# Two-state scans in a bidirectional Mamba kernel, with the carry and the softplus cap on other engines

## The chip, the cores and the metric

One Trainium2 chip, 8 cores, one batch element of x (2048 tokens, 1024 features) per core, the same program on all. The metric is the time on the device of the slowest core in microseconds. The profile is of one execution, on the core with the longest span.

## The reference, cut to what matters

```python
xn = layernorm(x)
def mamba(x, ...):                       # D_INNER 2048, D_STATE 16, chunk-free in the reference
    u, z = split(x @ win.T)
    u = silu(causal_conv4(u) + bconv)
    dt, B, C = split(u @ wx.T)           # 64, 16, 16 columns
    delta = softplus(dt @ wdt.T + bdt)
    h_t = exp(delta_t * A) * h_(t-1) + delta_t * u_t * B_t     # 16 states per channel
    y = (sum over states of h_t * C_t) + u * Dp
    return (y * silu(z)) @ wout.T
s = concat(mamba_f(xn), flip(mamba_b(flip(xn)))) @ wproj.T + bproj
g = silu(ffn(xn))                        # weights quantized to -1, 0, 1 from their mean size
out = x + s * g
```

## The kernel before

The main loop has NSTEP = 128 steps: 2 directions x 4 chunks of 512 tokens x 16 blocks of 128 channels. Step s works the 16 states of one block in one chunk, in four slots (g = 0 to 3) of four states each; G = 4s + g. Each engine gets its instructions in the order in which this loop writes them out by hand, and runs them strictly in that order; `b.wait` puts a semaphore wait in front of the next instruction of that engine, unless an earlier one covers it.

What a slot computes: ScalarE writes exp(delta * A) of each state into PSUM (`exp_dA`, L586; banks 0 to 2 in a ring, so that exponential i waits for scan i - 3). GpSimd writes delta * u * B into hb (`dbu_half`, L574, two states at a time, one to two groups ahead; it waits for the c_mul of the slot). VectorE scans in place in hb, one state of 512 columns at a time (`scan`, L602); its initial value is 0.0 in the first chunk of a direction and a column of hcar in the others. `h_carry` (L615 on GpSimd in slot 3, L618 on ScalarE otherwise) copies the last column of the four states into hcar for the next chunk. VectorE multiplies the four states by C (`c_mul`, L627), and TensorE adds them up in bank YB with an identity matrix (`y_acc`, L648). `gate` (L657) multiplies the sum by silu(z).

What else the slots hold, for later steps. Slot 0: delta's matmul of step s + 2 (`delta_mm`, L532, bank MC), its Exp on ScalarE (L539), the cap of the result on GpSimd (`delta_cap`, L543), the u projection of step s + 19 (`u_mm`, eight matmuls of L371, bank MU), and the gate of step s - 1. Slot 1: the z projection of s + 1 (`z_mm`, bank MZ), then `u_evac` (L400) and the Ln of softplus (`delta_ln`, L548). Slot 2: the convolution (`conv_mm`, L421 and L431, bank MC); at the end of a chunk the projection to dt, B and C (`dbc_mm`, L499, bank MU, and `dbc_evac`, L509). Slot 3: the two Silus, `u_silu` (L445) and `z_silu` (L456), with a table load before and after. At the start of the next step's slot 0 stands du = delta * u (`du_mul`, L554).

Background work fills TensorE at the end of every slot (`background`): first 64 units of eight matmuls that fold wout and wproj (L832, copied out by L841), then per chunk 32 units of the first FFN layer (L856, Relu by L865) and 8 x 4 parts of the second (L879, Silu by L891), at last the output products (L942, L953, L961, L969). The copy of a wp or first-layer unit is run on ScalarE in the following slot, ahead of everything else after the four exponentials (`act_evacs`). In the first 52 steps or so ScalarE also reads and quantizes the FFN weights (`act_stream`: L687, L712, L721), 3 or 4 passes a step.

## Time and profile before

| | |
|---|---|
| three runs | 3460.06, 3460.74, 3446.85 us; median 3460.06 |
| the profiled execution | 3442.55 us; span 3441.0 us on its slowest core (3425.6 to 3441.0) |
| mean granted TensorE clock | 0.860 on both dies |
| busy, share of span | VectorE 94%, ScalarE 72%, GpSimd 70%, TensorE matmul 68% |
| chain that ended last | VectorE 50%, issue 15%, ScalarE 15%, TensorE 10%, GpSimd 7%, DMA 2% |

Busy shares are means over a span whose phases differ: start (to about 100 us), the first steps, the wp units (330 to 760 us), FFN layers up to about 2760 us, then the output products. The duration of a row is that of one instruction as recorded; two instructions in a row on one engine overlap by some 0.1 us in the records, so the distance from start to start is shorter than the duration.

### The profile page before, as it was taken

The numbers are of one execution on the slowest core, as the hardware profiler recorded it, in microseconds if no ns is written. First come the engines' busy times: TensorE is split into PE (matmuls) and PEld (weight loads), VectorE is DVE, ScalarE is ACT, GpSimd is POOL, SyncE is SP. The second block draws the span as 40 slices with busy tenths as digits, with TensorE's granted clock in tenths as the row PEclk, the third lists the DMA queues.
The fourth block names the chain that finished last, engine by engine and source line by source line (L and its number), as shares of the span: only waits on it lengthen the run. The fifth ranks groups of instructions, "written<-read, shape, count | busy, mean of one in ns | idle before, by whom it ended". The sixth has DMA issues, their size and how long they took to land.

```text
span 3441.0 us, 38942 instructions; the slowest of 8 cores (3425.6 to 3441.0 us)
## 1 busy us (share of the span) xinstructions
PE 2327.8 (68%) x9124; PEld 897.0 (26%) x9124; DVE 3234.5 (94%) x2999; ACT 2467.2 (72%) x3852; POOL 2406.0 (70%) x1385
## 2 busy tenths in 40 slices
PE   6456776677645566567777777777777777767665
PEld 2112222222211222222222222222222222222222
DVE  4789998999889999999999999999999999999997
ACT  4567887999777888877777777677776665556562
POOL 1568876777667777787767777777777766666772
PEclk9667998998877788889999999989989898888887
DMA  9557867754443446533243333322232343544323
GB/s 209 153 118 162 167 142 155 143 147 134 142 139 98 119 120 145 163 97 96 80 131 96 98 88 97 115 84 75 83 121 75 99 128 107 180 138 135 123 69 99
DMA packets 329922, 418.90 MB, mean 122 GB/s; under 512 B 76000, under 2 KB 250720, under 8 KB 318432
## 3 DMA queue, kind: packets, MB, share of 16 engines
q1 hardware_dynamic: 301728, 381.11, 37.5%
q0 software_dynamic: 26960, 34.91, 7.6%
q8 instruction: 78, 1.28, 0.1%
q14 instruction: 148, 1.21, 0.1%
q10 hardware_dynamic: 1008, 0.40, 0.1%
HBM read 374.42 MB, written 76.81 MB: 131 GB/s over the span
## 4 chain that ended last, share of the span: by engine, by line
DVE 50%; issue 15%; ACT 15%; PE 10%; POOL 7%; DMA 2%; DVEq 0%; ACTq 0%; POOLq 0%; SPq 0%
DVE hb L602 36%; DVE hb L627 12%; ACT ps L586 8%; POOL hb L574 6%; PE ps L648 3%; PE ps L371 2%; DMA wx<-wx_sl_f 1%; ACT hcar L618 1%; DVE yb L657 1%; PE ps L879 1%; ACT L445 1%; PE ps L499 1%; PE ps L1044 1%; PE ps L942 1%; DMA arena<-w2t_sl 1%
## 5 line engine op out<-in xcount | busy, mean ns | idle before, releaser
L574 POOL TENSOR_TENSOR hb<-du,Bsl 128x1024 bf16<-128x1024 bf16 x1024 | 2153.0, 2122 | 773.2 <-DVE hb L627 726.1
L602 DVE TENSOR_TENSOR_SCAN hb<-ps,hcar,hb 128x512 bf16<-128x512 f32 x1536 | 1857.1, 1262 | 52.8 <-ACT ps L586 52.7
L586 ACT ACTIVATE ps<-delta,A_sb 128x512 f32<-128x512 bf16 x2048 | 1380.2, 687 | 581.4 <-DVE hb L602 575.5
L648 PE MATMUL ps<-hb,ident 128*128 128x512 bf16 x2048 | 637.8, 442 | 955.3 <-DVE hb L627 955.1
L627 DVE TENSOR_TENSOR hb<-hb,Csl 128x2048 bf16<-128x2048 bf16 x512 | 642.8, 1256 | 16.9 <-POOL hcar L615 8.2
L602 DVE TENSOR_TENSOR_SCAN hb<-ps,hb 128x512 bf16<-128x512 f32 x512 | 587.5, 1200 | 39.9 <-ACT ps L586 39.7
L371 PE MATMUL ps<-xn,win 128*128 128x512 bf16 x1920 | 566.9, 449 | 0.7 <-ACT xn L291 0.7
L648 PEld LDWEIGHTS ps<-hb,ident 128*128 128x128 bf16 x2048 | 183.6, 104 | 1352.8 <-issue 1251.9
L879 PE MATMUL ps<-big,slab 128*128 128x512 bf16 x1024 | 278.0, 420 | 34.2 <-ACT ev L891 34.2
L371 PEld LDWEIGHTS ps<-xn,win 128*128 128x128 bf16 x1920 | 206.3, 112 | 319.6 <-issue 181.8
L856 PE MATMUL ps<-xn,slab 128*128 128x512 bf16 x1024 | 262.1, 402 | 4.7 <-ACT ev L891 4.7
L942 PE MATMUL ps<-big,slab 128*128 128x512 bf16 x768 | 188.1, 399 | 6.3 <-DVE arena L969 6.3
L586 ACT ACT_TABLE_LOAD x127 | 162.9, 1283 | 3.7 <-DVE hb L602 1.4
L543 POOL TENSOR_SCALAR spe<-spe 128x512 bf16<-128x512 bf16 x128 | 149.4, 1167 | 13.2 <-ACT spe L539 2.7
L879 PEld LDWEIGHTS ps<-big,slab 128*128 128x128 bf16 x1024 | 105.0, 106 | 184.4 <-issue 91.5
L445 ACT ACT_TABLE_LOAD x110 | 141.1, 1283 | 2.2 <-PE ps L421 0.2
L856 PEld LDWEIGHTS ps<-xn,slab 128*128 128x128 bf16 x1024 | 103.8, 103 | 142.1 <-issue 38.5
L421 PE MATMUL ps<-uraw,diagc 128*128 128x512 bf16 x448 | 135.7, 417 | 0.0
L832 PE MATMUL ps<-big,slab 128*128 128x512 bf16 x512 | 127.5, 394 | 0.4 <-DVE gacc L700 0.4
L539 ACT ACTIVATE spe<-ps,cb 128x512 bf16<-128x512 f32 x128 | 87.4, 683 | 47.3 <-PE ps L532 45.9
L618 ACT ACTIVATE hcar<-hb 128x4 f32<-128x4 bf16 x288 | 59.7, 207 | 83.1 <-DVE hb L602 80.2
L942 PEld LDWEIGHTS ps<-big,slab 128*128 128x128 bf16 x768 | 77.2, 102 | 108.3 <-issue 30.1
(86 smaller groups left out, 1708.8 us busy)
## 6 DMA issues: line engine op xcount, KB each, us to landing
win<-winq SPq DMA_DIRECT2D x176, 256.0 KB, 2.9
arena<-w1t_sl SPq DMA_DIRECT2D x64, 512.0 KB, 5.9
slab<-w1q SPq DMA_DIRECT2D x32, 1024.0 KB, 5.0
arena<-w2t_sl SPq DMA_DIRECT2D x64, 512.0 KB, 4.9
slab<-w2q SPq DMA_DIRECT2D x32, 1024.0 KB, 5.6
slab<-wp_scr SPq DMA_DIRECT2D x24, 1024.0 KB, 5.3
winq<-win SPq DMA_DIRECT2D x64, 256.0 KB, 3.3
Bsl<-bc_scr SPq DMA_DIRECT2D x32, 512.0 KB, 6.3
```

The costliest lines, as they stand in the source:

```text
L371: e.matmul(out=o, lhsT=w, rhs=r, start=st, stop=sp),
L421: e.matmul(out=o, lhsT=w, rhs=i, start=st, stop=sp),
L445: e.activation(out=o, in_=i, func=AF.Silu, bias=bc), sA)
L543: sp_c[s] = b.op("gpsimd", lambda e: e.tensor_scalar(out=spe[:], in0=spe[:], scalar1=SPCAP, scalar2=0.0, op0=ALU.min, op1=ALU.max), sP)
L574: e.tensor_mul(out=o, in0=a1, in1=Bsl[:, (q % 5) * 2048 + h_ * 1024: (q % 5) * 2048 + (h_ + 1) * 1024] .rearrange("p (n t) -> p n t", n=2) ...
L586: a=A_sb[:, col:col + 1]: e.activation(out=o, in_=d, func=AF.Exp, scale=a), sA)
L602: scan_v[i] = b.op("vector", lambda e, h=h, a=a, ini=ini: e.tensor_tensor_scan(out=h, data0=a, data1=h, initial=ini, op0=ALU.mult, op1=ALU ...
L627: e.tensor_mul(out=o, in0=o, in1=i), sV)
L648: e.matmul(out=bank(YB), lhsT=ident[:], rhs=r, start=False, stop=sp), sPE if n == GN - 1 else None)
L856: r=xn_sl(k, c * TC, TC): e.matmul(out=bank(MB), lhsT=w, rhs=r, start=(k == 0), stop=(k == NKD - 1)),
L879: e.matmul(out=bank(MB), lhsT=w, rhs=r, start=st, stop=sp),
L942: e.matmul(out=bank(bk), lhsT=w, rhs=r, start=st, stop=sp),
```

## The change

A scan now takes two states, 1024 columns, in one instruction, with initial value 0.0. So that the second state does not continue the first, the factor at the first token of each state is zero: those columns of banks 0 to 3 are set to zero once for each direction (at G = 0 and G = 256), and the exponentials then write only the other 511 columns. The exponentials form a ring of two pairs in four banks; a pair waits for the scan of the pair two before it. What the factor at the first token would have carried over is added to the data: GpSimd computes A * delta at the first token for all 16 states (`fix_a`, slot 0, for step s + 1), ScalarE takes its exponential (`fix_b`, end of slot 0), GpSimd multiplies it by hcar (`fix_c`, slot 1), and adds it to the first columns of eight states at a time (`fix_add`, in slot 3 for the first half of step s + 1, in slot 1 for the second half of step s). This is done in the steps that have a carry.

Softplus: the cap on GpSimd is gone. ScalarE first writes relu(25 - (x + bias)) in place in PSUM, and then exp(25 - that), so Exp sees at most 25.

Bank MZ is gone, since the exponentials take four banks. u and z share MU: z moves from slot 1 to slot 2. dbc_mm moves from slot 2 to slot 1 and into MC. In the last steps delta uses MU, and the output products MB and MC.

```diff
-SPCAP = 72004899337.0
+SPCAP = 25.0
...
-        YB, MU, MZ, MC, MB = 3, 4, 5, 6, 7
+        YB, MU, MC, MB = 4, 5, 6, 7
...
-        for i_, v_ in enumerate((1e-5, MAGIC, -MAGIC)):
+        for i_, v_ in enumerate((1e-5, MAGIC, -MAGIC, SPCAP, 0.0, 0.0)):
...
-        def z_mm(s):
-            z_pe[s] = proj_mm("z", s, MZ)
+        def z_mm(s, bk=MU):
+            z_pe[s] = proj_mm("z", s, bk)
...
+        def dl_bank(s):
+            return MC if s <= NSTEP - LEAD + 2 else MU
...
-            b.wait("scalar", dl_pe[s], dl_rdy.get(s - 1), t_cst)
-            sp_e[s] = emptied[bk] = b.op("scalar", lambda e, i=bank(bk),
-                bc=cb[:, half * 32 + NET + et:half * 32 + NET + et + 1]:
-                e.activation(out=spe[:], in_=i, func=AF.Exp, bias=bc), sA)
-
-        def delta_cap(s):
-            b.wait("gpsimd", sp_e[s])
-            sp_c[s] = b.op("gpsimd", lambda e: e.tensor_scalar(out=spe[:], in0=spe[:],
-                           scalar1=SPCAP, scalar2=0.0, op0=ALU.min, op1=ALU.max), sP)
+            bk = dl_bank(s)
+            b.wait("scalar", dl_pe[s], dl_rdy.get(s - 1), t_cst, t_cb2)
+            tok = b.op("scalar", lambda e, i=bank(bk),
+                       bc=cb2[:, half * NET + et:half * NET + et + 1]:
+                       e.activation(out=i, in_=i, func=AF.Relu, scale=-1.0, bias=bc), sA)
+            b.wait("scalar", tok)
+            sp_e[s] = emptied[bk] = b.op("scalar", lambda e, i=bank(bk):
+                e.activation(out=spe[:], in_=i, func=AF.Exp, scale=-1.0, bias=cst[:, 3:4]), sA)
...
         def exp_dA(G, n):
...
-            b.wait("scalar", dl_rdy[s], scan_v[i - 3] if i >= 3 else emptied.get(i))
+            pi = 2 * G + n // 2
+            bk = 2 * (pi % 2) + n % 2
+            b.wait("scalar", dl_rdy[s], scan_v[pi - 2] if pi >= 2 else emptied.get(bk))
+            if G in (0, NSTEP * NG // 2) and n % 2 == 0:
+                z0 = first(s) + bk * TC
+                b.wait("scalar", t_cs, emptied.get(bk + 1) if pi < 2 else None)
+                b.op("scalar", lambda e, o=ps[:, z0:z0 + TC + 1:TC]: e.activation(
+                    out=o, in_=cst[:, 4:6], func=AF.Copy))
+            lo = 1 if fwd else 0
...
-            exp_a[i] = b.op("scalar", lambda e, o=bank(i % 3), d=dl_sl(s),
+            exp_a[i] = b.op("scalar", lambda e, o=bank(bk)[:, lo:lo + TC - 1],
+                            d=dl_sl(s)[:, lo:lo + TC - 1],
...
+        def fix_a(s):
+            j, et, fwd, c, half = info(s)
+            col, t0 = half * 256 + et * NS, first(s)
+            b.wait("gpsimd", dl_rdy[s], fix_t.get((s - 2, 1)), t_A)
+            fixa_t[s] = b.op("gpsimd", lambda e, o=acar_sl(s), a=A_sb[:, col:col + NS],
+                             d=dl_sl(s)[:, t0:t0 + 1].broadcast_to([P, NS]):
+                             e.tensor_mul(out=o, in0=a, in1=d), sP)
+
+        def fix_b(s):
+            b.wait("scalar", fixa_t[s])
+            fixb_t[s] = b.op("scalar", lambda e, o=acar_sl(s): e.activation(
+                out=o, in_=o, func=AF.Exp), sA)
+
+        def fix_c(s):
+            j, et, fwd, c, half = info(s)
+            b.wait("gpsimd", fixb_t[s], *[hcar_a[(s - NET) * NG + g] for g in range(NG)])
+            fixc_t[s] = b.op("gpsimd", lambda e, o=acar_sl(s),
+                             h=hcar[:, et * NS:(et + 1) * NS]:
+                             e.tensor_mul(out=o, in0=o, in1=h), sP)
+
+        def fix_add(s, h_):
+            t0 = first(s)
+            o = hb[:, 4096 * h_ + t0:4096 * h_ + t0 + 7 * TC + 1:TC]
+            b.wait("gpsimd", fixc_t[s], dbu_t[s * NG + 2 * h_ + 1], dbu_t[s * NG + 2 * h_])
+            fix_t[(s, h_)] = b.op("gpsimd", lambda e, o=o, a=acar_sl(s, h_):
+                                  e.tensor_add(out=o, in0=o, in1=a), sP)
+
+        def scan(G, p_):
             s, g = divmod(G, NG)
-            i = G * GN + n
-            b.wait("vector", exp_a[i], dbu_t[G])
-            h = hb_sl(G)[:, n * TC:(n + 1) * TC]
-            a = bank(i % 3)
-            ini = 0.0 if j % NCH == 0 else hcar[:, col:col + 1]
+            fwd = info(s)[2]
+            pi = 2 * G + p_
+            b.wait("vector", exp_a[2 * pi + 1], dbu_h[pi],
+                   fix_t[(s, g // 2)] if carried(s) else None)
+            h = hb_sl(G)[:, p_ * 1024:(p_ + 1) * 1024]
+            a = ps[:, (pi % 2) * 1024:(pi % 2 + 1) * 1024]
...
-                out=h, data0=a, data1=h, initial=ini, op0=ALU.mult, op1=ALU.add), sV)
+                out=h, data0=a, data1=h, initial=0.0, op0=ALU.mult, op1=ALU.add), sV)
...
-                bk = (MB, MU)[dm % 2] if snow[0] > NSTEP - LEAD else MB
+                bk = (MB, MC)[dm % 2] if snow[0] > NSTEP - LEAD else MB
...
-                for H in ((2 * G + 4, 2 * G + 5, 2 * G + 6), (2 * G + 5, 2 * G + 6),
-                          (2 * G + 5, 2 * G + 6), (2 * G + 5,))[g]:
-                    dbu_half(H, G - 1)
-                exp_dA(G, 2)
-                scan(G, 1)
+                if g == 0 and carried(s + 1):
+                    fix_a(s + 1)
+                elif g == 1 and carried(s + 1):
+                    fix_c(s + 1)
+                dbu_half(2 * G + (4 if g == 0 else 5), G - 1)
+                if g == 1 and carried(s):
+                    fix_add(s, 1)
+                if g == 0:
+                    dbu_half(2 * G + 5, G - 1)
+                if g != 3:
+                    dbu_half(2 * G + 6, G - 1)
+                elif carried(s + 1):
+                    fix_add(s + 1, 0)
...
                 elif g == 1:
-                    if s + 1 < NSTEP:
-                        z_mm(s + 1)
+                    if jd is not None:
+                        dbc_mm(jd, MC)
                     for a in us[1:]:
                         u_mm(a, MB)
                 elif g == 2:
+                    if s + 1 < NSTEP:
+                        z_mm(s + 1)
                     for a in us[:1]:
                         conv_mm(a)
-                    if jd is not None:
-                        dbc_mm(jd, MU)
                     for a in us[1:]:
                         conv_mm(a, MB)
+                exp_dA(G, 2)
                 exp_dA(G, 3)
-                scan(G, 2)
-                scan(G, 3)
+                scan(G, 1)
...
                 if g == 0:
                     if s + 2 < NSTEP:
                         delta_exp(s + 2)
-                        delta_cap(s + 2)
+                    if carried(s + 1):
+                        fix_b(s + 1)
                 elif g == 1:
...
                     if s + 2 < NSTEP:
                         delta_ln(s + 2)
-                elif g == 2:
                     if jd is not None:
-                        dbc_evac(jd, MU)
-                else:
+                        dbc_evac(jd, MC)
+                elif g == 3:
...
```

## Rows read from the trace of the kernel before

**Rows 1.** The page: busy us, share of the span and instructions of each engine
```profile
PE 2327.8 (68%) x9124; PEld 897.0 (26%) x9124; DVE 3234.5 (94%) x2999; ACT 2467.2 (72%) x3852; POOL 2406.0 (70%) x1385
```

**Rows 2.** The page's groups on VectorE: count, busy us, mean ns, idle before, releaser
```profile
L602 DVE TENSOR_TENSOR_SCAN hb<-ps,hcar,hb 128x512 bf16<-128x512 f32 x1536 | 1857.1, 1262 | 52.8 <-ACT ps L586 52.7
...
L602 DVE TENSOR_TENSOR_SCAN hb<-ps,hb 128x512 bf16<-128x512 f32 x512 | 587.5, 1200 | 39.9 <-ACT ps L586 39.7
...
L627 DVE TENSOR_TENSOR hb<-hb,Csl 128x2048 bf16<-128x2048 bf16 x512 | 642.8, 1256 | 16.9 <-POOL hcar L615 8.2
```

**Rows 3.** Groups of instructions on ScalarE, same columns
```profile
L539 ACT ACTIVATE spe<-ps,cb 128x512 bf16<-128x512 f32 x128 | 87.4, 683 | 47.3 <-PE ps L532 45.9 <-issue 0.2
...
L865 ACT ACTIVATE big<-ps,bcols_s 128x512 bf16<-128x512 f32 x128 | 85.9, 671 | 6.3 <-PE ps L856 6.3
...
L712 ACT ACTIVATE arena<-arena,cst,gacc 128x1024 f32<-128x1024 f32 x64 | 79.0, 1234 | 0.0
...
L841 ACT ACTIVATE ev<-ps 128x512 bf16<-128x512 f32 x64 | 37.2, 581 | 4.5 <-PE ps L832 3.0 <-DMA wp_scr<-ev 1.5
```

**Rows 4.** Groups of instructions on GpSimd, same columns
```profile
L574 POOL TENSOR_TENSOR hb<-du,Bsl 128x1024 bf16<-128x1024 bf16 x1024 | 2153.0, 2122 | 773.2 <-DVE hb L627 726.1 <-DMA Bsl<-bc_scr 19.2 <-PE ps L832 8.1
...
L543 POOL TENSOR_SCALAR spe<-spe 128x512 bf16<-128x512 bf16 x128 | 149.4, 1167 | 13.2 <-ACT spe L539 2.7
...
L615 POOL CAST hcar<-hb 128x4 f32<-128x4 bf16 x96 | 21.7, 226 | 119.4 <-DVE hb L602 119.4
```

**Rows 5.** Timeline, slots 1 to 0 of one step: start, us, engine, instructions [idle before]
```profile
2404.45 1.89 PE L371 MATMUL ps<-xn,win 128*128 128x512 bf16 x8
...
2408.08 1.20 DVE L627 TENSOR_TENSOR hb<-hb,Csl 128x2048 bf16<-128x2048 bf16 x1
...
2409.20 4.79 DVE L602 TENSOR_TENSOR_SCAN hb<-ps,hcar,hb 128x512 bf16<-128x512 f32 x4
...
2409.43 1.02 PE L648 MATMUL ps<-hb,ident 128*128 128x512 bf16 x4 [1.36 <-DVE hb L627]
...
2409.43 4.20 POOL L574 TENSOR_TENSOR hb<-du,Bsl 128x1024 bf16<-128x1024 bf16 x2 [1.22 <-DVE hb L627]
...
2411.23 1.89 PE L856 MATMUL ps<-xn,slab 128*128 128x512 bf16 x8
...
2414.72 0.67 ACT L865 ACTIVATE big<-ps,bcols_s 128x512 bf16<-128x512 f32 x1
...
2415.04 3.62 DVE L602 TENSOR_TENSOR_SCAN hb<-ps,hcar,hb 128x512 bf16<-128x512 f32 x3
...
2418.58 0.39 DVE L554 TENSOR_TENSOR du<-delta,uring 128x512 bf16<-128x512 bf16 x1
...
2419.12 1.23 DVE L627 TENSOR_TENSOR hb<-hb,Csl 128x2048 bf16<-128x2048 bf16 x1
...
2419.20 1.92 ACT L586 ACTIVATE ps<-delta,A_sb 128x512 f32<-128x512 bf16 x3
...
2420.27 2.45 DVE L602 TENSOR_TENSOR_SCAN hb<-ps,hcar,hb 128x512 bf16<-128x512 f32 x2
...
2420.50 1.86 PE L648 MATMUL ps<-hb,ident 128*128 128x512 bf16 x4 [2.49 <-DVE hb L627]
...
2422.29 0.60 PE L532 MATMUL ps<-dbc,wdt 64*128 64x512 bf16 x1
```

**Rows 6.** Busy time by stretch of 6 us: engines, then granted clock, DMA, GB/s
```profile
2418.00:2424.00 6.00, 3.51 (x9) 0.97 (x9) 5.85 (x7) 5.35 (x8) 3.67 (x3) 0.67 0.00 0
```

**Rows 7.** Timeline of VectorE, one product with C
```profile
2987.95 2.94 DVE L627 TENSOR_TENSOR hb<-hb,Csl 128x2048 bf16<-128x2048 bf16 x1
```

**Rows 8.** L554, once a step, in three stretches: duration, first and last start
```profile
L554 DVE TENSOR_TENSOR du<-delta,uring x16: 390/394/402, 977.1 to 1359.0; 128x512 bf16<-128x512 bf16 x16
...
L554 DVE TENSOR_TENSOR du<-delta,uring x16: 391/394/397, 1779.9 to 2145.3; 128x512 bf16<-128x512 bf16 x16
...
L554 DVE TENSOR_TENSOR du<-delta,uring x15: 391/396/406, 2194.9 to 2544.8; 128x512 bf16<-128x512 bf16 x15
```

More of the change, by code:

```diff
@@ L163, in build_program @@
         hcar = sb("hcar", NET * NS, F32)
+        acar = sb("acar", 2 * NS, F32)
         yb = sb("yb", 2 * TC)
@@ L180, in build_program @@
         cst = sb("cst", 16, F32)
+        cb2 = sb("cb2", 2 * NET, F32)
         lnst = sb("lnst", 48 + 32 + 48, F32)
@@ L460, in build_program @@
         dbu_t, cmul_v = {}, {}
-        dl_pe, sp_e, sp_c, dl_rdy = {}, {}, {}, {}
+        dl_pe, sp_e, dl_rdy = {}, {}, {}
+        fixa_t, fixb_t, fixc_t, fix_t = {}, {}, {}, {}
         wx_pe = [None]
@@ L577, in dbu_half, with first @@
                              .rearrange("p (n t) -> p n t", n=2)), sP)
+        dbu_h = {}
+        def first(s):
+            return 0 if info(s)[2] else TC - 1
         def exp_dA(G, n):
@@ L584, in exp_dA, with acar_sl @@
+            lo = 1 if fwd else 0
             col = half * 256 + et * NS + g * GN + n
-            exp_a[i] = b.op("scalar", lambda e, o=bank(i % 3), d=dl_sl(s),
+            exp_a[i] = b.op("scalar", lambda e, o=bank(bk)[:, lo:lo + TC - 1],
+                            d=dl_sl(s)[:, lo:lo + TC - 1],
                             a=A_sb[:, col:col + 1]: e.activation(
                                 out=o, in_=d, func=AF.Exp, scale=a), sA)
-        def scan(G, n):
-            s, g = divmod(G, NG)
-            j, et, fwd, c, half = info(s)
-            i = G * GN + n
-            b.wait("vector", exp_a[i], dbu_t[G])
-            h = hb_sl(G)[:, n * TC:(n + 1) * TC]
-            a = bank(i % 3)
-            col = et * NS + g * GN + n
-            ini = 0.0 if j % NCH == 0 else hcar[:, col:col + 1]
-            if j % NCH:
-                b.wait("vector", hcar_a[G - NET * NG])
+        def acar_sl(s, h_=None):
+            o = (s % 2) * NS
+            return acar[:, o:o + NS] if h_ is None else acar[:, o + 8 * h_:o + 8 * h_ + 8]
@@ new lines, in carried @@
+        def carried(s):
+            return s < NSTEP and info(s)[0] % NCH != 0
+        def fix_a(s):
[5 more added lines that the diff above has]
+                             e.tensor_mul(out=o, in0=a, in1=d), sP)
@@ L613, in h_carry @@
             if g == NG - 1:
-                b.wait("gpsimd", scan_v[G * GN + GN - 1])
+                b.wait("gpsimd", scan_v[2 * G + 1])
                 hcar_a[G] = b.op("gpsimd", lambda e: e.tensor_copy(out=dst, in_=src), sP)
             else:
-                b.wait("scalar", scan_v[G * GN + GN - 1])
+                b.wait("scalar", scan_v[2 * G + 1])
                 hcar_a[G] = b.op("scalar", lambda e: e.activation(out=dst, in_=src,
@@ L623, in c_mul @@
             q = s // NET * NG + g
-            b.wait("vector", scan_v[G * GN + GN - 1], hcar_a.get(G), t_C[q])
+            b.wait("vector", scan_v[2 * G + 1], hcar_a.get(G), t_C[q])
             cmul_v[G] = b.op("vector", lambda e, o=hb_sl(G),
@@ L1076, in build_program @@
                    scalar2=None, op0=ALU.mult), sV)
+        b.wait("vector", t_cst)
+        t_cb2 = b.op("vector", lambda e: e.tensor_scalar(
+            out=cb2[:].rearrange("p (h k) -> p h k", h=2),
+            in0=cb[:].rearrange("p (h k) -> p h k", h=2)[:, :, NET:2 * NET], scalar1=-1.0,
+            scalar2=SPCAP, op0=ALU.mult, op1=ALU.add), sV)
         nd = 4
         for a in range(NET):
-            u_mm(a, (MU, MZ)[a % 2])
+            u_mm(a, (MU, 3)[a % 2])
             u_evac(a)
```

25 lines of the change are left out of this document (13 added, 12 removed).

## The prediction

> **What bounds the kernel now.** I read four views. The page's busy row comes first [rows 1]: VectorE works 94% of the span, GpSimd 70%, ScalarE 72%, so VectorE is the engine to cost, and the others can only matter by when they deliver. Its groups [rows 2] say what it does: 2048 scans of 512 columns (2445 us together) and 512 products with C (643 us). The idle columns of the same rows say how rarely it waits: 92.7 us in front of scans, nearly all of it for the exponentials of L586, in 2048 scans. Then one step's order of work [rows 5]. In slot 2 (the 4 scans that begin at 2409.20) every engine but VectorE has slack: the feed-forward matmuls of L856 end at 2413.12, and ScalarE comes for them at 2414.72. But ScalarE's chain in slot 3 has next to none: from 2414.72 it runs without a pause up to and into the three exponentials of 2419.20, the second of which is out at 2420.5, and the scan that needs the first of them starts at 2420.27. The last view is the period of a step: 24.99 us with a carry (third row), 25.46 us while ScalarE also quantizes (first), 24.36 us without carry (second) [rows 8]. There are 128 steps of four slots, 96 with a carry, 32 (the first chunk of each direction) without.
>
> The profiled execution took 3442.55 us with a span of 3441.0 us. The sum below is made against it; the median of the runs, 3460.06, lies 17.5 us above, which I add at the end. A measurement of this kernel can tell 0.5% (17 us) from no change.
>
> **VectorE, the gain.** In [rows 5] three scans with a carry pointer take from 2415.04 to the next operation at 2418.58: 1.18 us each, start to start. The one without pointer is recorded 62 ns shorter (1262 and 1200) [rows 2], so 1.12. For a scan of 1024 columns the trace has no row. Bounds: if nothing of the fixed part is shared, a pair costs 2 x 1.12 = 2.24 (the pointer is gone for all); if a start costs all that a 512 product has over its columns, less. The product with C (2048 columns, 1.15 us start to start from 2419.12 to 2420.27) and du (512 columns, 2418.58 to 2419.12 with a wait inside) leave about 0.06 us of fixed cost, so I take 2.19, and 2.13 to 2.24 as ends. A carried step saves 8 x (2.36 - 2.19) = 1.36 us, times 96 = 131 us; an uncarried one 8 x 0.05 = 0.4, times 32 = 13 us. The Trainium skill (DVE: opcode table, instruction layouts, handler registers and perf-mode slots, section 6, Feedback) says that the built-in scan runs at half throughput; by that rule the columns themselves cost the same in one long scan as in two short ones, and only the fixed part of one start is saved; the sum would be the same.
>
> **GpSimd: what leaves and what comes.** The cap leaves (128 x 1.17 us = 149 us [rows 4]). In come, per carried step, fix_a, fix_c and two fix_add: 4 x 96 = 384 small operations. Nearest row: the 128x4 cast of L615, 226 ns [rows 4]. I take 0.25 us and 0.1 us more for fix_add, which waits for the product in front of it on its own engine (ends: 0.2 and 0.6). In busy time that is about even. The order matters, though. A product with C and a GpSimd product exclude one another: the one at 2987.95 took 2.94 us instead of 1.2 [rows 7]. The Trainium skill (SBUF — State Buffer, section "SBUF: two separate sides") gives the reason: VectorE with two SBUF inputs and GpSimd take an exclusive lock on shared ports for the whole instruction; the trace agrees. The code lets GpSimd start after a c_mul, 0.22 us behind; two dB·u halves take 4.2 us, and before the change they fit below 4 scans (4.72 us). Now they lie below two pairs (4.38): 0.05 us of lock wait in slot 2. With fix_add between them in slot 1 it is 4.22 + 0.35 + 0.22 against 4.38, 0.4 us; in slot 3 fix_add stands behind a half when du_mul wants the ports, 0.3 us. That is 0.75 us a carried step where nothing else holds VectorE, some 60 steps, 45 us. Against it stands what is lost there now, 512 x (1256 - 1200 ns) = 29 us (the mean [rows 2] against an undisturbed one, 2408.08 [rows 5]), mostly from the cap in slot 1, which goes.
>
> **ScalarE, slot 0.** Relu (a second pass, 0.69 as L539 [rows 3]) lies ahead of the Exp, which waits for it (0.1), and fix_b adds 0.2: one microsecond between the arrival of delta's matmul and the exponentials of slot 1. Those are now wanted in pairs, and earlier: at 2 x 2.19 + 0.58 (gate) = 4.96 us after the slot's first scan begins, where there were 5.3 for the first and 6.5 for the second. Delta's matmul ends 2.6 us after that scan when TensorE is at its lower clock (2422.29 + 0.60 against 2420.27 [rows 5]). Without quantizing that gives 2.65 + 0.7 + 0.8 + 0.2 + 1.3 = 5.6, late by 0.6 in the steps at the lower clock; with one quantizing pass (L712, 1.23 recorded [rows 3], 1.1 start to start) 1.0 to 1.9 late. About 45 steps quantize (192 passes by the code, 64 of them L712 [rows 3], 3 or 4 a step). They already lose some 0.5 us a step to ScalarE (25.46 against 24.99) [rows 8], so I charge 0.6 us x 45 = 27 us more. The Ln that waited for GpSimd's cap no longer does; it waited off the path, worth nothing.
>
> **TensorE to ScalarE, slots 2 and 3: the term that decides.** z's eight matmuls move from slot 1 to slot 2, in front of conv and of the background unit (wp or first FFN layer: 64 + 128 units [rows 3], one a slot, 48 steps). And the c_mul that releases TensorE's work of a slot now stands behind a pair instead of one scan: one scan, 1.2 us, later against the slot's end. Slot 2 after the change, from the end of c_mul at the upper clock: 0.15 until y_acc starts, y_acc and conv 1.80 (2409.43 to 2411.23), z 1.7 (eight like those of 2404.45, 1.89 recorded), the unit 1.89: 5.5 us. ScalarE comes for the unit after the slot's last scan (2.19 later), h_carry and two exponentials (1.5 together): at 3.7. It waits 1.75 us in front of the table load, and since its chain in slot 3 has no slack (2420.5 against 2420.27) [rows 5], VectorE waits as long: 48 x 1.7 = 82 us. What is hidden behind that: the lock wait of slot 3.
>
> **The clock.** At the step's turn the granted clock of a 6 us stretch falls today to 0.67 [rows 6], that is, part of it at 1.2 instead of 2.4 GHz, after TensorE had stood idle for 2.49 us (at 2420.50) [rows 5], and four matmuls take 1.86 instead of 1.02. After the change slot 1 holds only y_acc and a unit (2.6 us), and then nothing for 3.1 us until slot 2's c_mul. I expect the dip to move there in most steps, just where the chain is tight: half of slot 2's work, some 2.5 us, at half speed adds 1.5 us (ends 0 and 3.4). In the 48 steps that is 0.8 x 72 = 58 us; in 24 steps of the second FFN layer, where its Silu follows the same unit, 0.6 us, 14 us.
>
> **Smaller things.** dbc_mm moves one slot earlier; ScalarE waits for it as before, but one pair (2.2) is left to cover it instead of three scans (3.5), and conv (0.9) no longer stands ahead of it: 0.4, taken as 1 us, at 7 chunk ends, 7 us. The bank at 3 and the zero columns cost a few small operations at the start. acar, cb2, bank changes at the end: nothing.
>
> **Sum.** 131 + 13 + 29 gained = 173. Given back: 45 + 27 + 82 + 58 + 14 + 7 = 233. Net 60 us slower: 3442.6 + 60 = 3502.6, and 17.5 more against the median: **3520 us** (+1.7%).
>
> **Rivals.**
> (B) The dip does not move: z, y_acc and conv run at 2.4 GHz. Then 72 us fall out and 12 us are gained: 3448, no change. For it: the trace also shows idle stretches of over 2 us without a fall. Chance 0.15.
> (C) The other side: slot 2's unit is ready when ScalarE comes. It decides at 3.7 us from the end of c_mul; if TensorE gets through in that time (a y_acc that starts earlier, ScalarE later because it carries quantizing over from slot 2), the 82 and 72 us fall, the 27 also halves: 173 - 45 - 14 - 7 = 107 gained, 3353 us. Against it: y_acc is first in TensorE's order and waits for c_mul, and 5.5 stands against 3.7. For it: VectorE's work is surely less, and a few 0.1 us a slot turn the sum. Chance 0.3.
> (D) GpSimd is the bound: a fix operation costs 0.6 us, not 0.25. Then 0.75 becomes 1.8 us a step, on 60 steps 65 us more: 3585. The cast of 0.226 speaks against. Chance 0.07.
> (E) The long scan does not save: a pair stays at 2.24. 40 us less gained: 3560. Chance 0.05.
> My forecast has 0.43.
>
> The lower end of the range, 3350, is (C); the upper, 3600, is the forecast with the dip at its bound in most steps. Below lies part of (C)'s better half, above an even worse dip: 0.1 each. The likeliest case's own range is 3470 to 3600. Faster takes (C) and a little of (B), 0.32; same most of (B), 0.13; slower the rest, 0.55.
>
> **What would show it.** Right: the scan group at 1024 elements near 2.26 us recorded; VectorE's idle time in front of scans on ScalarE's exponentials up from 93 to some 250 us; ScalarE waiting in front of L865 and L841 for TensorE some 100 us, now 11; a granted clock that is low in slot 2. Wrong: if these two waits stay below 30 us, the decisive term falls and the time is near (C); if a pair takes 2.4, (E); if c_mul's mean is above 1.5 us, (D).

## The result, and where the profile of the changed kernel shows the time

The changed kernel takes 3583.49 us (median of four, 3578.36 to 3603.24), the kernel before 3454.58 in the runs beside it. The ratio is 1.0385, 95% interval 1.0337 to 1.0433. That is 129 us slower, and 3520 was forecast. Later ratios are each against runs of the kernel before on the same chip, whose medians there were between 3447 and 3458; where two kernels are compared, the difference of the ratios is turned into us with 3455. Some executions of any of the kernels show the cores of a die at a lower granted clock and run some per cent longer; the medians include them and the ratios leave the worst of them out, so where a median and its ratio disagree (3534.44 and 3555.04 us below), the ratio is what counts.

Busy time first, which answers to [rows 1]:

```profile
PE 2355.6 (66%) x8944; PEld 907.7 (25%) x9124; DVE 3108.7 (87%) x1979; ACT 2481.7 (69%) x4080; POOL 2349.6 (66%) x1641
...
DVE 30%; ACT 25%; PE 22%; issue 17%; POOL 3%; DMA 2%; SPq 0%; ACTq 0%; DVEq 0%; another core or an unknown queue 0%; POOLq 0%
```

The second line is the chain that ended last. VectorE's share of it fell from 50% to 30%, ScalarE's rose from 15% to 25% and TensorE's from 10% to 22%. VectorE's busy time fell by 125.8 us (3234.5 to 3108.7), its idle time rose from 206.5 to 475.5 us, by 269.0; the difference is the 143.2 us by which the span grew (3441.0 to 3584.2). The medians differ by 14 us less. So the gain came, and waits took twice as much back. They stand in VectorE's groups (idle before them at the end of the row), which answer to [rows 2], and in its waits (us in total, times, longest):

```profile
L657 DVE TENSOR_TENSOR_SCAN hb<-ps,hb 128x1024 bf16<-128x1024 f32 x1024 | 2318.1, 2280 | 334.4 <-ACT ps L609 192.4 <-ACT hcar L673 66.7 <-POOL hb L645 55.8
L682 DVE TENSOR_TENSOR hb<-hb,Csl 128x2048 bf16<-128x2048 bf16 x512 | 622.2, 1215 | 33.7 <-POOL hcar L670 28.9 <-POOL acar L625 2.7
...
L561 DVE TENSOR_TENSOR du<-delta,uring 128x512 bf16<-128x512 bf16 x128 | 67.7, 529 | 6.3 <-ACT delta L555 6.3
```

```profile
DVE hb L657 <- ACT ps L609: 192.4, 136, 7.5
...
DVE hb L657 <- ACT hcar L673: 66.7, 13, 8.3
...
DVE hb L657 <- POOL hb L645: 55.8, 79, 6.6
...
DVE hb L657 <- POOL hb L581: 17.0, 7, 2.5
```

Idle time before scans is 334.4 us, where it was 92.7: 259 for ScalarE, the rest for GpSimd. ScalarE's own groups say whom it waited for [rows 3], and GpSimd's what the new operations cost [rows 4]:

```profile
L447 ACT ACT_TABLE_LOAD x110 | 141.1, 1283 | 86.2 <-PE ps L433 68.4 <-PE ps L423 17.0
...
L920 ACT ACTIVATE big<-ps,bcols_s 128x512 bf16<-128x512 f32 x128 | 86.6, 676 | 105.0 <-PE ps L911 105.0
L548 ACT ACTIVATE ps<-ps,cb 128x512 f32<-128x512 f32 x128 | 82.7, 646 | 81.2 <-PE ps L539 81.1
...
L896 ACT ACTIVATE ev<-ps 128x512 bf16<-128x512 f32 x64 | 37.5, 586 | 60.8 <-PE ps L887 51.6 <-DMA wp_scr<-ev 5.3 <-remote 3.9
```

```profile
L645 POOL TENSOR_TENSOR hb<-hb,acar 128x8 bf16<-128x8 bf16 x192 | 46.4, 241 | 28.4 <-POOL hb L581 0.9 <-DVE du L561 0.4
L625 POOL TENSOR_TENSOR acar<-A_sb,delta 128x16 f32<-128x16 f32 x96 | 45.0, 469 | 0.3 <-issue 0.3
L637 POOL TENSOR_TENSOR acar<-acar,hcar 128x16 f32<-128x16 f32 x96 | 22.3, 232 | 1.9 <-ACT acar L629 1.6
```

In front of L920 and L896 (L865 and L841 before) ScalarE waits 165.8 us, where it was 10.8 (156.6 of it for TensorE, where it was 9.3); in front of the table load of u's Silu 86.2. One step in the timeline shows the order of events; it answers to [rows 5]:

```profile
2495.99 2.29 DVE L657 TENSOR_TENSOR_SCAN hb<-ps,hb 128x1024 bf16<-128x1024 f32 x1 [1.98 <-ACT ps L609]
...
2503.16 1.20 DVE L682 TENSOR_TENSOR hb<-hb,Csl 128x2048 bf16<-128x2048 bf16 x1
...
2504.27 2.28 DVE L657 TENSOR_TENSOR_SCAN hb<-ps,hb 128x1024 bf16<-128x1024 f32 x1
...
2504.50 1.86 PE L703 MATMUL ps<-hb,ident 128*128 128x512 bf16 x4 [4.54 <-DVE hb L682]
...
2506.16 2.69 PE L911 MATMUL ps<-xn,slab 128*128 128x512 bf16 x8
...
2506.76 0.23 POOL L645 TENSOR_TENSOR hb<-hb,acar 128x8 bf16<-128x8 bf16 x1
...
2507.09 2.29 DVE L657 TENSOR_TENSOR_SCAN hb<-ps,hb 128x1024 bf16<-128x1024 f32 x1 [0.54 <-POOL hb L645]
...
2510.64 1.02 PE L703 MATMUL ps<-hb,ident 128*128 128x512 bf16 x4 [1.79 <-DVE hb L682]
...
2511.50 1.89 PE L373 MATMUL ps<-xn,win 128*128 128x512 bf16 x8
...
2514.17 1.89 PE L911 MATMUL ps<-xn,slab 128*128 128x512 bf16 x8
...
2516.15 0.69 ACT L920 ACTIVATE big<-ps,bcols_s 128x512 bf16<-128x512 f32 x1 [1.97 <-PE ps L911]
2516.86 1.28 ACT L447 ACT_TABLE_LOAD   x1
...
2520.64 2.52 ACT L609 ACTIVATE ps<-delta,A_sb 128x511 f32<-128x511 bf16 x4
...
2522.04 2.29 DVE L657 TENSOR_TENSOR_SCAN hb<-ps,hb 128x1024 bf16<-128x1024 f32 x1 [1.98 <-ACT ps L609]
```

Slot 2 begins with the product after 2509.3. TensorE works y_acc, z, the convolution and the unit from 2510.64 to 2516.06. ScalarE stands 1.97 us in front of the copy, and 1.98 us are lost by VectorE in front of the next step's first scan, whose exponentials stand behind the two Silus of slot 3. This is the chain that the prediction worked out, with 1.75 us. Sorted by the place of each scan in its step, the trace has 82 waits of this kind in front of a step's first scan, 127 us in all (next to nothing before), without the first three steps. But the granted clock is low in slot 1 here, not in slot 2 (stretches by time, the clock is the third value from the end):

```profile
2504.00:2507.00 3.00, 2.50 (x6) 0.89 (x7) 2.55 (x2) 1.76 (x5) 2.36 (x3) 0.56 0.00 0
2510.00:2516.00 6.00, 5.31 (x26) 2.35 (x27) 6.00 (x5) 2.22 (x5) 4.20 (x2) 1.00 0.18 58
```

Before the 1.86 us of y_acc, slot 1's first work, TensorE had stood idle for 4.54 us: from slot 0's product to slot 1's three pairs of states are scanned now, where it was five single ones, and the first of these pairs (2495.99) came 1.98 us late. z, gone from slot 1, has its place only behind that y_acc. And the scan at 2507.09 waits 0.54 us for fix_add, which stands on GpSimd behind a dB·u half.

### The profile page after: what moved, and what is told of

Read it like the earlier page. It is cut to its first block, busy times and chain, and to the rows that moved or that the text cites. A ratio compares the mean times of both kernels' runs of the same rounds, so it can differ in the third digit from the quotient of the medians.

```text
span 3584.2 us, 37023 instructions; the slowest of 8 cores (3563.2 to 3584.2 us)
## 1 busy us (share of the span) xinstructions
PE 2355.6 (66%) x8944; PEld 907.7 (25%) x9124; DVE 3108.7 (87%) x1979; ACT 2481.7 (69%) x4080; POOL 2349.6 (66%) x1641
## 4 chain that ended last, share of the span: by engine, by line
DVE 30%; ACT 25%; PE 22%; issue 17%; POOL 3%; DMA 2%; SPq 0%; ACTq 0%; DVEq 0%; another core or an unknown queue 0%; POOLq 0%
DVE hb L657 16%; ACT ps L609 14%; DVE hb L682 11%; PE ps L373 6%; PE ps L703 6%; PE ps L997 3%; POOL hb L581 2%; ACT L609 2%; PE ps L423 2%; ACT L447 2%; DVE yb L712 2%; PE ps L911 1%; DMA Bsl<-bc_scr 1%; ACT zb L458 1%; PE ps L502 1%
## 5 line engine op out<-in xcount | busy, mean ns | idle before, releaser
L657 DVE TENSOR_TENSOR_SCAN hb<-ps,hb 128x1024 bf16<-128x1024 f32 x1024 | 2318.1, 2280 | 334.4 <-ACT ps L609 192.4
L609 ACT ACTIVATE ps<-delta,A_sb 128x511 f32<-128x511 bf16 x2048 | 1312.2, 676 | 243.3 <-DVE hb L657 241.3
L703 PE MATMUL ps<-hb,ident 128*128 128x512 bf16 x2000 | 660.7, 461 | 1053.4 <-DVE hb L682 1012.5
L682 DVE TENSOR_TENSOR hb<-hb,Csl 128x2048 bf16<-128x2048 bf16 x512 | 622.2, 1215 | 33.7 <-POOL hcar L670 28.9
L373 PE MATMUL ps<-xn,win 128*128 128x512 bf16 x1874 | 534.5, 433 | 5.6 <-issue 2.6
L934 PE MATMUL ps<-big,slab 128*128 128x512 bf16 x1002 | 275.8, 421 | 12.6 <-ACT ev L946 11.0
L997 PE MATMUL ps<-big,slab 128*128 128x512 bf16 x752 | 203.7, 427 | 8.4 <-DVE arena L1024 7.2
L447 ACT ACT_TABLE_LOAD x110 | 141.1, 1283 | 86.2 <-PE ps L433 68.4
L920 ACT ACTIVATE big<-ps,bcols_s 128x512 bf16<-128x512 f32 x128 | 86.6, 676 | 105.0 <-PE ps L911 105.0
L887 PE MATMUL ps<-big,slab 128*128 128x512 bf16 x500 | 139.4, 425 | 6.7 <-ACT ev L896 5.6
L548 ACT ACTIVATE ps<-ps,cb 128x512 f32<-128x512 f32 x128 | 82.7, 646 | 81.2 <-PE ps L539 81.1
L423 PE MATMUL ps<-uraw,diagc 128*128 128x510 bf16 (+3 forms) x443 | 121.8, 386 | 0.6 <-DVE hb L682 0.2
L402 ACT ACTIVATE uraw<-ps 128x512 bf16<-128x512 f32 x128 | 74.3, 580 | 38.8 <-PE ps L373 38.8
```

What stands on the lines that cost most here:

```text
L373: e.matmul(out=o, lhsT=w, rhs=r, start=st, stop=sp),
L423: e.matmul(out=o, lhsT=w, rhs=i, start=st, stop=sp),
L447: e.activation(out=o, in_=i, func=AF.Silu, bias=bc), sA)
L609: a=A_sb[:, col:col + 1]: e.activation(out=o, in_=d, func=AF.Exp, scale=a), sA)
L657: scan_v[pi] = b.op("vector", lambda e, h=h, a=a: e.tensor_tensor_scan(out=h, data0=a, data1=h, initial=0.0, op0=ALU.mult, op1=ALU.add), sV)
L682: e.tensor_mul(out=o, in0=o, in1=i), sV)
```

## Experiments

**The copy of the late unit.** In slot 3 only, the copies go behind the two Silus.

```diff
-                for f in act_evacs:
-                    f()
-                act_evacs.clear()
+                if g != 3:
+                    for f in act_evacs:
+                        f()
+                    act_evacs.clear()
...
-                    for f in silu_evacs:
+                    for f in act_evacs + silu_evacs:
                         f()
+                    act_evacs.clear()
```

> The changed kernel; in slot 3 ScalarE copies the background unit of slot 2 out after its two Silus instead of ahead of the table load. Theory (ScalarE waits for slot 2's late unit at the head of its slot 3 chain, and VectorE behind it): about 1.3 to 1.9 us less in each of the 48 steps with such units, 60 to 90 us, so some 3500 us against 3583; the wait in front of scans on ScalarE falls from 192 to some 110 us. Rival (the second pass of softplus in slot 0, or GpSimd's carry additions, carry the loss): the same time within 15 us.

Measured: 3510.05 us, ratio 1.0159 (1.0124 to 1.0195), 78 us less than the changed kernel. The wait for the unit has fallen (105.0 to 29.1), but another has grown (85.4 to 118.4 for the table load), and scans wait 147.3 us behind L609, where 192.4 had been and 110 were expected:

```profile
ACT L447 <- PE ps L433: 92.7, 77, 3.2
...
ACT big L920 <- PE ps L911: 29.1, 23, 1.9
ACT L447 <- PE ps L423: 25.7, 17, 3.2
```

The timeline of this kernel shows what is behind it. Where the clock is low in slot 2 (second line; the first is y_acc one slot earlier), y_acc and z take 5.3 us, the convolution comes late, and the next step's first scan waits 2.93 us, more than in the step shown of the changed kernel:

```profile
2448.55 1.02 PE L703 MATMUL ps<-hb,ident 128*128 128x512 bf16 x4 [3.34 <-DVE hb L682]
...
2454.70 1.86 PE L703 MATMUL ps<-hb,ident 128*128 128x512 bf16 x4 [3.40 <-DVE hb L682]
...
2456.36 3.62 PE L373 MATMUL ps<-xn,win 128*128 128x512 bf16 x8
...
2461.29 1.28 ACT L447 ACT_TABLE_LOAD   x1 [3.05 <-PE ps L433]
...
2467.05 2.29 DVE L657 TENSOR_TENSOR_SCAN hb<-ps,hb 128x1024 bf16<-128x1024 f32 x1 [2.93 <-ACT ps L609]
```

So the late unit is a cause, worth 78 us. The lower clock is seen behind what is left of the wait; what it is worth is not shown.

**z back into slot 1**, in bank MC, with the convolution in MU; at the seven chunk ends z stays in slot 2.

```diff
                         dbc_mm(jd, MC)
+                    elif s + 1 < NSTEP:
+                        z_mm(s + 1, z_bank(s))
...
-                    if s + 1 < NSTEP:
-                        z_mm(s + 1)
+                    if jd is not None and s + 1 < NSTEP:
+                        z_mm(s + 1, z_bank(s))
                     for a in us[:1]:
-                        conv_mm(a)
+                        conv_mm(a, MU)
```

> The changed kernel with z's matmuls back in slot 1, in the bank that conv had, and conv in u's bank, so that only z's place differs. Theory: slot 2's unit ends 1.7 us earlier, nearly when ScalarE comes; 60 to 85 us less, like the evacuation put late, plus some for slot 2's end in the second FFN layer; about 3500 us. Rival (z's place is of no matter, the loss is the later c_mul, the Relu or the carry): within 20 us of 3583.

Measured: 3577.63 us, ratio 1.0312 (1.0261 to 1.0363), only 25 us less, with intervals that overlap: the theory missed. In its timeline a step's first scan (at 2509.20) waits only 0.25 us, but the clock is low in slot 1, where z now stands, and the loss is one slot earlier, in front of slot 3's first scan (the last line):

```profile
2517.72 1.87 PE L703 MATMUL ps<-hb,ident 128*128 128x512 bf16 x4 [3.50 <-DVE hb L682]
...
2519.38 3.62 PE L373 MATMUL ps<-xn,win 128*128 128x512 bf16 x8
...
2522.79 2.35 PE L911 MATMUL ps<-xn,slab 128*128 128x512 bf16 x8
...
2525.24 0.69 ACT L920 ACTIVATE big<-ps,bcols_s 128x512 bf16<-128x512 f32 x1 [3.98 <-PE ps L911]
...
2527.22 2.29 DVE L657 TENSOR_TENSOR_SCAN hb<-ps,hb 128x1024 bf16<-128x1024 f32 x1 [1.31 <-ACT ps L609]
```

Here and in the first experiment TensorE had stood idle for 3.4 or 3.5 us, and z's eight matmuls took 3.62; putting z there moves the late unit from slot 2 to slot 1.

**z in slot 2, in the kernel before**, nothing else of the change.

```diff
                 elif g == 1:
-                    if s + 1 < NSTEP:
-                        z_mm(s + 1)
...
                 elif g == 2:
+                    if s + 1 < NSTEP:
+                        z_mm(s + 1)
```

> The kernel before with only z's matmuls moved from slot 1 to slot 2, in its own bank as before. Theory (z's place costs only together with the pairs, since a c_mul behind one scan leaves 4.9 us and the unit then ends about when ScalarE comes): within 15 us of the kernel before, and ScalarE waits in front of L865 and L841 grow from 11 us to at most 60. Rival (z in slot 2 alone makes the loss, by its 1.7 us or by the clock): 50 us or more slower.

Measured: 3502.67 us, ratio 1.0120 (1.0078 to 1.0162), 41 us more, nearer the rival. The dip goes into slot 2 with z (y_acc still takes 1.02 us, z then 3.41), though all scans still have 512 columns:

```profile
2404.57 1.02 PE L648 MATMUL ps<-hb,ident 128*128 128x512 bf16 x4 [3.08 <-DVE hb L627]
...
2405.43 3.41 PE L371 MATMUL ps<-xn,win 128*128 128x512 bf16 x8
...
2411.77 0.69 ACT L865 ACTIVATE big<-ps,bcols_s 128x512 bf16<-128x512 f32 x1 [1.84 <-PE ps L856]
...
2417.06 2.46 DVE L602 TENSOR_TENSOR_SCAN hb<-ps,hcar,hb 128x512 bf16<-128x512 f32 x2 [1.56 <-ACT ps L586]
```

The same kernel with the copy behind the Silus:

> The kernel before with z in slot 2, and slot 3's copy after the Silus. Theory (z in slot 2 costs by the late unit at the head of slot 3's chain, made late by the lower clock): 25 to 40 us less than 3503, back within 15 us of the kernel before. Rival (the loss is u_silu's wait for conv, or the rest of TensorE's work): above 3490.

Measured: 3466.38 us, ratio 1.0028 (0.9997 to 1.0058): some 31 of the 41 us come back, and the interval includes no loss at all. In the traces the first scans of a step wait 64 us with z in slot 2, and 7 with the copy late. So this loss belongs to z's place and the copy's place, not to the long scans.

**The carry.** First without it (`carried` returns False: what one chunk hands to the next is left out).

> The changed kernel without fix_a, fix_b, fix_c and fix_add: the state is not carried from one chunk to the next, so that part of the computation is left out. Theory: only the 0.54 us wait in slot 1 and some 0.3 us of lock and du_mul wait in each of 96 steps go, 50 to 80 us. Rival (GpSimd's carry additions are the main loss): 130 us or more, back at the kernel before.

Measured: 3534.44 us, ratio 1.0171 (1.0125 to 1.0216), 74 us less. Then with all of it, but added for one group of four states at a time, as soon as its two halves are written:

```diff
-                   fix_t[(s, g // 2)] if carried(s) else None)
+                   fix_t[(s, g)] if carried(s) else None)
...
-                if g == 1 and carried(s):
+                if g == 0 and carried(s):
                     fix_add(s, 1)
...
-                elif carried(s + 1):
+                if g == 0 and carried(s):
+                    fix_add(s, 2)
+                elif g == 1 and carried(s):
+                    fix_add(s, 3)
+                elif g == 2 and carried(s + 1):
                     fix_add(s + 1, 0)
```

> The changed kernel with the carry added group by group (four states at a time), each as soon as its data is written, so that no scan waits for a sum that has just been made, and none stands ahead of du_mul in slot 3. Theory: the 0.54 us wait in front of the scan of slot 2 goes, and 0.1 to 0.3 us in slot 3: 30 to 60 us less than 3583, nearly all of what leaving the carry out brought (74). Rival (what costs is GpSimd's time or ScalarE's small exponential): within 15 us of the changed kernel.

Measured: 3555.04 us, ratio 1.0184 (1.0142 to 1.0226), 69 us less, all but 5 of what leaving the carry out gave, with 192 more small operations. The cost lay in when the scans get the sum, not in the work.

**The cap.** The softplus as before, cap on GpSimd:

> The changed kernel with the softplus of before: one Exp on ScalarE, the cap on GpSimd at the end of slot 0's work, where GpSimd now stands idle for 3.8 us. Theory: slot 0's chain on ScalarE gets 0.8 us shorter; worth 0.5 us a step while ScalarE quantizes, little later: 20 to 45 us less. Rival (the second pass is the main loss): 100 us or more. Other rival (GpSimd is the bound): the cap makes it slower by 30 us or more.

Measured: 3588.86 us, ratio 1.0370 (1.0304 to 1.0436), no change clear of the interval, which is some 23 us to either side. The 20 to 45 us of the theory are not seen; the lower half of them is not excluded by this run alone.

**Combinations.** On top of the first experiment, in slots 0 to 2 of steps 4 to 79 unit and copy are written one slot on, so that the copy runs where ScalarE waits for h_carry:

> The changed kernel with slot 3's copy after the Silus, as in the first experiment, and in the other slots of steps 4 to 79 the copy of a background unit put where ScalarE waits anyway, ahead of h_carry in the slot after. Theory: the waits in front of L920 and L896 no longer stand on the path in any slot, 15 to 40 us less than the first experiment's 3510, near 3480. Rival (the bank is then free too late and TensorE's units delay y_acc and gate): slower than 3510.

Measured: 3499.35 us, ratio 1.0125 (1.0092 to 1.0157), 12 us beyond the first experiment, where 15 to 40 were expected, with intervals that overlap. With the carry by group as well, with the cap on GpSimd (the first text) and with the softplus of the change (the second):

> The three of them together: copies put in idle places, the carry by group, the cap back on GpSimd. Theory: the waits add up along the same chain, so what each brings alone adds for the most part: 3583 - 75 - 25 - 45 - 20 = 3420, some 1% below the kernel before. Rival (another wait takes each one's place): above 3450.

> All parts but one: the copies in idle places and the carry by group, with the two-pass softplus on ScalarE as in the change. Theory: with the other waits gone, slot 0's longer chain shows: 15 to 40 us more than 3426. Rival (the pass is hidden, as the fourth experiment had it): the same within 10 us.

Measured: 3425.76 us, ratio 0.9918 (0.9888 to 0.9948), and 3424.73 us, ratio 0.9893 (0.9862 to 0.9924). Both are faster than both kernels, by 1% than the kernel before; the Relu pass costs nothing here, where the intervals (some 10 us to either side) would show 27 us. With z in slot 1 on top of the former:

> All parts of the last experiment, and z's matmuls back in slot 1 as in the second one. Its trace shows what is left in slot 3: u_silu waits 1.7 us for conv, which stands behind z at the lower clock in slot 2. Theory: with z in slot 1 conv starts 1.7 to 3.4 us earlier, the dip moves to slot 1, where units' copies now stand in idle places: 60 to 120 us less than 3426, near 3330. Rival (the dip then delays something in slot 1, as it did in the second experiment): between 3400 and 3430.

Measured: 3429.52 us, ratio 0.9905 (0.9876 to 0.9934), nothing more: a second miss for z in slot 1.

**Is it the quantizing?** Two passes cut to 16 columns (most of the weights then are not quantized), in three kernels:

```diff
-            q_a[i] = b.op("scalar", lambda e: e.activation(out=sl, in_=sl, func=AF.Identity,
+            q_a[i] = b.op("scalar", lambda e: e.activation(out=sl[:, :16], in_=sl[:, :16], func=AF.Identity,
...
-            q_a[i] = b.op("scalar", lambda e: e.activation(out=dst, in_=sl, func=AF.Sign,
+            q_a[i] = b.op("scalar", lambda e: e.activation(out=dst[:, :16], in_=sl[:, :16], func=AF.Sign,
```

> The kernel before, with the two quantizing passes of a weight block cut to 16 of 1024 columns (128 passes; the rest of the weights is not quantized, the mean-size passes stay). ScalarE loses some 115 us of work in steps 8 to 56. Theory (in the kernel before ScalarE costs the path only a little there, 25.6 us a step against 24.9 elsewhere): 20 to 45 us less than before, ratio 0.987 to 0.994. Rival (ScalarE sets the time there already): over 60 us less.

> The changed kernel with the same cut. Theory (the changed kernel loses in the quantizing steps because ScalarE's queue is full, not because of Relu alone): it gains 30 us more from the cut than the kernel before does, so 60 to 80 us less than the changed kernel, and its ratio to the kernel before is 1.015 to 1.021. Rival (the late unit of slot 2 and the carry lose the same time with or without quantizing): it gains what the kernel before gains, 20 to 45 us, ratio about 1.028.

> The changed kernel with the late copies and the carry by group, with the same cut. Today it is 1% below the kernel before, though its steps without quantizing take 1.0 us less each and 1.4 were expected. Theory (in steps 8 to 56 ScalarE, 93% busy, holds back what the long scans give): with the cut these steps gain too, 45 us beyond what the kernel before gains, some 3340 us, ratio 0.967. Rival (the rest of the gain is lost elsewhere, at the chunk turns and in TensorE's cold work): the same gain as the kernel before, about 3390 us, ratio 0.98.

Measured: before 3450.57 us, ratio 1.0006 (0.9989 to 1.0024); changed 3604.99, 1.0409 (1.0347 to 1.0472); with the parts 3406.33, 0.9881 (0.9849 to 0.9912). Not one of the three ratios moves beyond its interval, which is 6, 22 and 11 us to either side. ScalarE's load in those steps costs the kernel before nothing, and the kernel with the parts nothing that could be seen; of the changed kernel only the expected 60 to 80 us are excluded, not 20. All three theories miss.

**The convolution ahead of z in slot 2.**

```diff
-                    if s + 1 < NSTEP:
-                        z_mm(s + 1)
                     for a in us[:1]:
                         conv_mm(a)
+                    if s + 1 < NSTEP:
+                        z_mm(s + 1)
```

> The changed kernel with the late copies and the carry by group, and with the convolution ahead of z on TensorE in slot 2. ScalarE's table load before u's Silu waits 101.5 us for the convolution there (88 and 16 waits, up to 3.2 us), 0.2 us in the kernel before. Theory (z's eight matmuls, at the lower clock 3.1 us, keep the convolution from being ready, and this is where most of the rest of the gain is lost): those waits fall below 30 us, 40 to 80 us less, some 3365 us, ratio 0.967 to 0.980. Rival (z is then late by the same amount in front of its own Silu, or the scan that would wait is covered): 3400 to 3425 us, ratio above 0.984.

> The changed kernel with the convolution ahead of z on TensorE in slot 2, nothing else. Its table load waits 85 us for the convolution, in the steps in which no copy stands ahead of it; where a copy does, the copy waits for the last of slot 2's matmuls in any order. Theory: 25 to 50 us less than the changed kernel, ratio 1.023 to 1.031. Rival (order does not matter, z's Silu waits): the same as the changed kernel, above 1.034.

Measured: 3413.67 us, ratio 0.9913 (0.9881 to 0.9946) against 0.9893 without it, and 3567.49, 1.0339 (1.0321 to 1.0357), some 16 us less than the changed kernel, with intervals that touch. In the former kernel the wait that the edit aims at is nearly gone (80.4 us before the edit, 3.9 with it), yet the time stays, and the wait for delta's matmul is longer (94.2 before, 145.3 with it):

```profile
ACT ps L548 <- PE ps L539: 94.2, 83, 6.3
ACT L447 <- PE ps L433: 80.4, 88, 3.2
```

```profile
ACT ps L548 <- PE ps L539: 145.3, 99, 6.3
...
ACT L447 <- PE ps L433: 3.9, 18, 0.7
```

In a step with a unit the copy that now stands behind the Silus waits instead, and the scan still waits 1.15 us:

```profile
2401.74 1.28 ACT L447 ACT_TABLE_LOAD   x1
...
2405.20 0.69 ACT L923 ACTIVATE big<-ps,bcols_s 128x512 bf16<-128x512 f32 x1 [0.99 <-PE ps L914]
...
2407.20 2.52 ACT L609 ACTIVATE ps<-delta,A_sb 128x511 f32<-128x511 bf16 x4
...
2408.60 2.29 DVE L657 TENSOR_TENSOR_SCAN hb<-ps,hb 128x1024 bf16<-128x1024 f32 x1 [1.15 <-ACT ps L609]
```

## Why the prediction was right or wrong

**The direction was right, and so was the mechanism of the largest term, ScalarE behind a late unit of TensorE.** Of the prediction's signs, the long scan is recorded at 2.280 us (2.26 forecast), the idle time of scans on exponentials rose from 93 to 259 us (250 forecast), the two waits of ScalarE for TensorE from 9 to 157 us (100 forecast). Two long scans in a row take 4.46 us (the pair at 2510.41) where four short ones took 4.79 [rows 5]. The low clock was forecast in slot 2; it is mostly in slot 1.

**The size, against the spans.** The forecast sum was 60 us, the spans differ by 143; 83 us are missing. Term by term from the rows above:

| | forecast | in the profile |
|---|---|---|
| scans | 144 gained | 126 gained: busy time of L657 against both groups of L602 |
| lock waits of the product | 29 gained | 21 gained: mean 1215 ns against 1256, x 512 |
| waits for exponentials (Relu 27, slots 2 and 3 82, clock 58 and 14, dbc 7) | 188 lost | 166 lost: 259.1 - 92.7 |
| GpSimd and the carry | 45 lost | 107 lost: 55.8 for fix_add, 20 more in front of scans, 17 in front of the product, 14 in du |
| the rest of VectorE's busy and idle time | 0 | some 17 lost |

The waits for exponentials agree by place too, not only in the sum: in front of a step's first scan 127 us, where the late unit and the clock had 154 together; in front of slot 1's first scan 21, where Relu had 27. The chunk ends (dbc, 7 us) were put too low: the first scans of slots 2 and 3 wait 58 us there in all seven, where it was 35.

**The step that failed is the carry, 45 us.** The prediction charged it as time in which VectorE and GpSimd lock each other out, put the half of it into slot 1, and counted it for some 60 of the 96 steps that have a carry. What happens is a plain wait: slot 2's first scan needs the sum of all eight states, and fix_add comes behind a dB·u half on GpSimd (0.54 us in the step shown). 75 of the 79 waits for it have 0.53 to 0.64 us, in most of the steps with a carry. Leaving the carry out brings 74 us and adding it by group 69. Over 96 steps that is 0.77 and 0.72 us a step, where 0.75 was forecast, so the price of a step came out right by another mechanism than the one named, and the number of steps was wrong. By these runs the term was too small by 24 to 29 us. The rows give at most 62, since they hold more than the carry: three of the 79 waits (2.5, 5.9 and 6.6 us) are not of this kind, the two longest with GpSimd itself waiting for the load of B; slot 0's product waits 28.9 us for GpSimd's cast of the carry, where it was 8.2 [rows 2], but still 20.0 in the run without the carry's additions; and of the 14 us in du (mean 529 ns against 417) some 9 lie in eight operations before 340 us, in steps without a carry. The lock at slot 3 that was forecast for each step, 0.3 us, is not seen in the median of du (427 ns, 395 before). The cost was never in the operations: fix_add takes 241 ns, fix_c 232, near the 250 assumed; fix_a alone has 469.

The carry is the largest part of what is missing, not all of it: the scans gave 18 us less than forecast, the product 8 less, and some 17 us have no term at all. One sum of a rival is off as well: a pair at 2.24 us (E) gains 8 x 0.05 x 128 = 51 us less, not 40.

**The Relu term, 27 us, is in the trace but not in the time.** It assumed that ScalarE is late in front of slot 1 because it is busy. That wait is there: 21 us in the changed kernel, 12 with the quantizing passes cut, 5 with the cap back on GpSimd. But the time did not follow. With the other parts in place, the kernel with the cap has 0.9918 and the one with the Relu pass 0.9893, where 27 us would be 0.008 the other way; alone, the cap put back gives no change clear of its interval. Another wait takes the place of the one removed. And the period that the prediction read as ScalarE's limit in the quantizing steps [rows 8] does not come from the quantizing passes: cutting them left the kernel before at 1.0006.

**The term that decides, 82 us, held.** The single step shows 1.97 us for the 1.75 worked out, and moving the copy brought 78 us; what the low clock cost in front of that copy is in the 78. The condition of rival (C), a unit ready within 3.7 us, did not come about in that step: it took 5.4 us (2510.64 to 2516.06) even at the upper clock.

**The clock, 72 us, was right in kind and for the most part wrong in place.** The prediction put the fall into slot 2. In the changed kernel's trace (steps 3 to 105, groups of four recorded whole) y_acc takes over 1.5 us in 75 of 95 slots 1 and in 34 of 93 slots 2; before it was 8 of 99 and 12 of 88. In each timeline shown an idle stretch of TensorE stands ahead of the fall: 4.54 us in front of slot 1 in the changed kernel, 3.40 in front of slot 2 in the first experiment, 3.50 in front of slot 1 with z there, 3.08 in front of slot 2 in the kernel before with z moved. But the length of that stretch alone does not decide: in the first experiment y_acc takes 1.02 us after 3.34 us of idle time, and one slot later 1.86 after 3.40. In the step shown of the changed kernel the copy of slot 1's unit waits 0.91 us behind the low clock, ahead of the stall in slot 2. The clock's own share was not isolated: no experiment here keeps it up.

**What stays open.** Carry by group and late copies, the cap left with ScalarE, bring 0.9893, some 170 us less than the change (one by one the parts brought 78, 12 and 69), but only 1% less than the kernel before, where the scans alone give 126 us. Scans still stand idle for 186.1 us, where it was 92.7:

```profile
L657 DVE TENSOR_TENSOR_SCAN hb<-ps,hb 128x1024 bf16<-128x1024 f32 x1024 | 2307.8, 2276 | 186.1 <-ACT ps L609 118.7 <-ACT hcar L673 61.8 <-POOL hb L645 3.3
```

That quantizing takes the rest is excluded; that z ahead of the convolution does, too; z in slot 1 does not bring it. These edits moved the wait they aimed at, and another one took its place. One explanation was only argued: the exponentials come in pairs now, a pair may only start when the whole pair two before is scanned, and a scan only when both are there, so that ScalarE has less lead in slot 3, which holds two table loads and two Silus. More banks for exponentials would test it, and none is free, so it was not tried.

## What to carry to other kernels

Halving the number of instructions on the busiest engine is a gain that can be counted beforehand (126 of 144 us here), but a larger instruction also delays what is released between its parts; count for each consumer how much cover it loses, and move its copy or add to where its engine stands idle anyway. A small operation on another engine is priced by who waits for its result, not by its duration: the same sums added for four states instead of eight were worth 69 us. And matmuls that are moved out of a slot leave an idle stretch, so ask what then runs at the lower clock and who stands directly behind it.

## What the runs showed of the hardware that was not expected

- The granted clock was 0.56 in a 3 us stretch after 4.54 us without a matmul, and four matmuls took 1.86 us there and 1.02 in the next slot; z's eight took 3.62 in the first two experiments and 1.89 in the step shown of the changed kernel. The fall came back in a different slot when matmuls were moved; the kernel before with z one slot later lost 41 us, and the share of the clock in that was not isolated.
- An operation on GpSimd over 16 columns of float32, one operand broadcast from a bf16 column (fix_a), has a mean of 469 ns, where the same size without broadcast has 232. It is not the broadcast: 69 of the 96 take under 0.4 us (0.21 at 2518.69). 24 take over 1 us. Each of these starts 0.06 to 0.10 us after a product with C on VectorE and ends 0.07 to 0.08 us after it, as in the two rows below, and none of the 69 short ones starts while a product runs. So most of what its mean has over 232 ns is time beside a product, not work:

```profile
1488.37 1.22 DVE L682 TENSOR_TENSOR hb<-hb,Csl 128x2048 bf16<-128x2048 bf16 x1
```

```profile
1488.47 1.19 POOL L625 TENSOR_TENSOR acar<-A_sb,delta 128x16 f32<-128x16 f32 x1
```
